# Building the routing table of two mixture-of-experts layers with bf16 one-hots and prefix sums on TensorE

## The chip, the cores and the metric

The kernel runs on one core of a Trainium2 chip. One launch computes the whole network. The metric is the device time of that launch in microseconds (us), the median of a few runs. TensorE is called PE in the rows (PEld is its weight load), VectorE DVE, ScalarE ACT, GpSimd POOL and SyncE SP.

## What is computed

1250 nodes of 768 features go through a graph attention network (three layers, 12, 12 and 1 heads), a mixture of experts, a second graph attention network (two layers, 4 and 1 heads) and a second mixture of experts; each of the four is added to x. Only the two expert layers are touched here. Cut to what matters:

```python
# first expert layer (balanced)
logits = flat @ router_w.T                       # 1250 x 8
probs = softmax(logits); topk_probs, topk_idx = top_k(probs, 2)
importance = probs.sum(axis=0)
running = 1 + 0.1 * (importance - 1) + 0.01
balanced = topk_probs / running[topk_idx]; balanced /= balanced.sum(-1)
h = silu(flat @ w1[e].T); outs = h @ w2[e].T     # 768 -> 256 -> 768, 8 experts
combined = (outs[topk_idx] * balanced).sum()     # two experts a node
# second expert layer
gates = one_hot(top_idx) * top_vals              # softmax probabilities, not renormalised
h = relu(x @ W1[e] + b1[e]); y = h @ W2[e] + b2[e]   # 768 -> 384 -> 768
out = sum_e gates[e] * y[e]
```

## The kernel before

All five engines run one program each, written in order by hand and tied together by semaphores. `N` = 1250 nodes are `T` = 10 tiles of `P` = 125; `EX` = 8 experts; an expert's nodes are packed into tiles of `ST` = 128 rows. A layer of experts (`Moe`, M) is run only for the two experts picked for each node, so before it starts a **routing table** must be made: which node stands in which row of which tile.

The stage around the change, the same in both layers (m0 with `M.balanced`, m1 with `M.bias`):

1. `norm_nodes` in the attention layer's tail normalises the last tile of nodes. TensorE transposes it (L1313) and multiplies with the router (L1301). ScalarE stores every tile of normalised nodes to `xn_rows` in DRAM (L1618, its own DMA queue, q10); each store raises `M.xn_out`.
2. `moe_vector` (L2194 on) takes the 125x80 logits out of PSUM: maximum, difference, exp on ScalarE, sum, reciprocal, product; that is the softmax. Two calls of `pick` (L2216 to L2220) then make the one-hots of the two best experts from the probabilities, and L2224 adds them. Every instruction is followed by a wait for its own semaphore (`step`).
3. TensorE (L1328, L1329) multiplies the sum of one-hots with a strict triangle (how many nodes before this one in its tile) and with ones (how many in the whole tile), f32.
4. VectorE adds these up over the ten tiles, one instruction a tile (L2232), finds each expert's number of tiles (L2237 to L2240), adds those up over the eight experts, one instruction an expert (L2243), and has each pick's slot (L2250, L2251), split into tile and row (L2256 to L2259).
5. It writes two sets of one-hots, `M.in_tile` (125 x 20 x 32, times the node's number, L2260, L2261) and `M.in_row` (125 x 20 x 128, L2264), both f32. Ahead of L2264 it waits for `M.xn_out`. L2264 raises `M.placed`.
6. TensorE multiplies them, 20 matmuls of 125 x 128 by 125 x 32 (L1340), so that `banks[5]` holds the node number for each row (128) and tile (32). VectorE casts it into `M.list` (L2270) and raises `M.listed`.
7. GpSimd waits for `M.listed`, copies a column (L899) and issues an indirect DMA that gathers 128 rows of `xn_rows` into `M.xg` (L901). TensorE transposes these (L1335, `transposes_of`) and the loop over experts and tiles begins (L1353, L1362), with a gather for the next tile in each round (L910).

SyncE's queue (q1) loads the experts' weights: in both layers those of expert 0 ahead of this stage, in m1 those of expert 1 too, in m0 three pieces of the next layer's projection first and expert 1 only after `M.listed`. After the list VectorE computes the gates (the second half of `moe_vector`), in m0 also `add_loops`, and then copies the experts' outputs out of PSUM.

An f32 matmul stands as two instructions in the profile (20 matmuls of L1340 are x40).

## Time and profile before

| | us |
|---|---|
| median of 3 runs | 3188.53 (3185.21 to 3191.78) |
| the profiled execution, its own time | 3190.26 |
| its span | 3188.6 |
| m0: first instruction on the logits to GpSimd's copy of the list | 1604.01 to 1632.76 |
| m1: the same | 2873.97 to 2902.72 |
| TensorE busy in the span | 2831.6 (89%) |
| VectorE busy in the span | 1934.1 (61%) |

Times inside the profile count from the start of the span; the 1.66 us between the span and the execution's own time lie outside of it. A share of busy time says little here: the two stages of the table are 57.5 us, in which TensorE mostly waits for VectorE or VectorE for TensorE. The granted clock of TensorE is given as a share of 2.4 GHz.

### The profile page before, as it was taken

The page shows a single profiled execution, that of the slowest core. Times are in us where ns is not written, and L with a number is a line of the kernel's source. Part 1 is how long each engine was busy: PE and PEld are TensorE (multiplying, and loading weights), DVE is VectorE, ACT ScalarE, POOL GpSimd, SP SyncE. Part 2 cuts the span into 40 slices and gives each one's busy share as a digit, 9 for nine tenths or more (in the row PEclk, how much of TensorE's full clock was granted, in tenths as well). Part 3 has the DMA queues.
Part 4 walks back from the last instruction along what each step waited for, and adds up shares of the span by engine and source line. Part 5 has one row for each costly group of instructions (what it writes and reads, how often), then busy time and mean ns, then how long its engine had stood idle before and what let it go on. Part 6 is the DMA issues. An engine that isn't in the chain of part 4 may idle for free.

```text
span 3188.6 us, 39274 instructions
## 1 busy us (share of the span) xinstructions
PE 2831.6 (89%) x11843; PEld 1873.7 (59%) x11844; DVE 1934.1 (61%) x3795; ACT 1148.6 (36%) x1901; POOL 130.5 (4%) x187
## 2 busy tenths in 40 slices
PE   5996999998789999888968799889999898996993
PEld 4664566665456666554656544478887555565772
DVE  6888999986799999566331234586652334632113
ACT  1223788883268888512023311121121220201110
POOL 0000000000000000000001310000000000000113
PEclk9998999999899999999969899989999999997997
DMA  3000111101011111101145621122213110114536
GB/s 96 20 15 34 61 51 53 51 25 45 32 50 48 48 55 41 45 6 35 54 158 198 196 95 55 44 80 89 81 52 125 39 49 15 35 62 145 188 117 210
DMA packets 81802, 231.05 MB, mean 72 GB/s; under 512 B 14333, under 2 KB 27079, under 8 KB 79177
## 3 DMA queue, kind: packets, MB, share of 16 engines
q1 hardware_dynamic: 58410, 165.02, 14.2%
q0 software_dynamic: 16144, 47.16, 5.0%
q10 hardware_dynamic: 7125, 17.28, 1.6%
q8 instruction: 71, 1.16, 0.2%
q14 instruction: 52, 0.43, 0.0%
HBM read 177.71 MB, written 54.43 MB: 73 GB/s over the span
## 4 chain that ended last, share of the span: by engine, by line
PE 40%; DVE 6%; DMA 5%; issue 2%; ACT 1%; SPq 0%; POOL 0%; ACTq 0%; DVEq 0%; POOLq 0%
PE psum L1209 16%; PE psum L1045 10%; PE psum L1353 5%; PE psum L1362 4%; PE psum L1176 2%; DMA arena<-y_rows,arena 1%; DVE arena L1819 1%; PE psum L1301 1%; DMA arena<-xn_rows,arena 1%; PE psum L1340 1%; DVE arena L1965 1%; DMA arena<-raw 1%; DMA arena<-in_L_w 0%; ACT arena L1650 0%; PE psum L1335 0%
## 5 line engine op out<-in xcount | busy, mean ns | idle before, releaser
L1045 PE MATMUL psum<-arena 128*125 128x384 f32 (+1 forms) x1776 | 639.8, 518 | 4.4 <-ACT arena L1443 4.2
L1238 PE MATMUL psum<-arena 125*65 125x313 f32 (+1 forms) x1920 | 573.9, 431 | 16.2 <-DVE arena L1953 11.1
L1209 PE MATMUL psum<-arena 125*125 125x256 f32 (+3 forms) x2040 | 510.8, 411 | 4.8 <-DVE arena L2028 4.2
L1045 PEld LDWEIGHTS psum<-arena 128*125 128x125 f32 x1776 | 331.0, 189 | 282.2 <-issue 111.6
L1209 PEld LDWEIGHTS psum<-arena 125*125 125x125 f32 x2040 | 381.9, 188 | 123.6 <-DVE arena L2028 4.5
L1238 PEld LDWEIGHTS psum<-arena 125*65 125x65 f32 x1920 | 261.4, 138 | 237.3 <-issue 17.3
L1978 DVE SCALAR_TENSOR_TENSOR arena<-arena,edge_counts 125x625 f32<-125x625 f32 x480 | 381.6, 805 | 26.2 <-ACT arena L1555 26.2
L1229 PE MATMUL psum<-arena,spread 126*125 126x313 f32 x1240 | 380.5, 428 | 4.0 <-DMA arena<-r_rows 1.6
L1542 ACT ACTIVATE arena<-arena,el 125x625 f32<-125x625 f32 x464 | 374.3, 807 | 0.0
L1909 DVE CUSTOM_DVE_ANT_0 arena<-arena,no_edge_bias 125x1250 bf16<-125x1250 f32 x250 | 363.5, 1454 | 1.4 <-DMA arena<-el_rows 0.9
L1229 PEld LDWEIGHTS psum<-arena,spread 126*125 126x125 f32 x1240 | 233.3, 189 | 119.8 <-issue 5.5
L1555 ACT ACTIVATE arena<-psum,el 125x625 f32<-125x625 f32 x310 | 242.1, 781 | 141.5 <-PE psum L1229 127.3
L1819 DVE CUSTOM_DVE_ANT_0 arena<-arena 125x512 bf16<-125x512 f32 (+1 forms) x120 | 93.8, 781 | 193.2 <-ACT arena L1443 179.7
L1531 ACT ACTIVATE arena<-arena,el 125x625 f32<-125x625 f32 x120 | 97.6, 817 | 303.8 <-DVE arena L1965 303.6
L1353 PE MATMUL psum<-arena 128*128 128x128 f32 x1416 | 176.6, 285 | 14.9 <-issue 12.7
L1353 PEld LDWEIGHTS psum<-arena 128*128 128x128 f32 x1416 | 173.6, 201 | 24.5 <-issue 15.9
L1362 PE MATMUL psum<-arena 128*128 128x384 f32 x472 | 164.1, 495 | 15.3 <-ACT arena L1650 13.7
L1443 ACT ACTIVATE arena<-psum 125x384 f32 (+3 forms) x120 | 62.4, 523 | 315.9 <-PE psum L1045 312.1
L2308 DVE TENSOR_TENSOR arena<-psum,arena 128x384 f32<-128x384 f32 x48 | 24.5, 553 | 217.5 <-PE psum L1362 217.5
L1555 ACT ACTIVATE arena<-arena,el 125x625 f32<-125x625 f32 x170 | 136.7, 806 | 29.9 <-DVE arena L2074 16.7
L2012 DVE TENSOR_SCALAR small<-psum 125x1 f32<-125x1 f32 x60 | 9.3, 155 | 215.6 <-PE psum L1209 189.9
L1176 PE MATMUL psum<-arena 125*125 125x384 f32 (+3 forms) x360 | 108.5, 462 | 29.0 <-DVE arena L1981 29.0
(220 smaller groups left out, 2644.3 us busy)
## 6 DMA issues: line engine op xcount, KB each, us to landing
arena<-el_rows SPq DMA_DIRECT2D x49, 610.4 KB
arena<-in_L_ffn_W SPq DMA_DIRECT2D x16, 1152.0 KB, 9.1
y_rows<-arena SPq DMA_DIRECT2D x47, 384.0 KB, 2.6
arena<-r_rows SPq DMA_DIRECT2D x22, 610.4 KB
arena<-in_L_w SPq DMA_DIRECT2D x16, 768.0 KB, 6.2
raw<-arena POOLq DMA_DIRECT2D x38, 250.0 KB, 3.7
arena<-raw SPq DMA_DIRECT2D x8, 1000.0 KB
arena<-in_x SPq DMA_DIRECT2D x20, 375.0 KB
```

Source lines behind the costliest of these rows:

```text
L1045: ins = e.matmul(bank[0:P, 0:w], L.xt[u][:, k, :], L.w_sb[:, k, at:at + w], start=(k == 0), stop=(k == L.KT - 1))
L1176: ins = e.matmul(banks[2 + 2 * d + c][0:P, 0:w], Ph[0][:, s, d * P:(d + 1) * P], (L.zh[u] if L.spill else L.z)[:, s, at:at + w], start=(s ...
L1209: ins = e.matmul(banks[2 + 2 * (j % 2) + c][0:P, 0:w], Ph[half][:, s, d * P:(d + 1) * P], (L.zh[u] if L.spill else L.z)[:, s, at:at + w], ...
L1229: ins = e.matmul(o[:, at:to], spread[:, :], L.r2[half][:, s % 3, at:to], start=True, stop=True)
L1238: ins = e.matmul(o, L.z[:, s, h, :], Ph[half][:, s, at:to], start=(s == 0), stop=(s == T - 1))
L1353: ins = e.matmul(banks[6][:, ci * ST:(ci + 1) * ST], M.w1s[u][:, k, ci * 128:(ci + 1) * 128], M.xgt[:, k, :], start=(k == 0), stop=(k == C ...
L1362: ins = e.matmul(banks[2 + c][:, 0:C // 2], M.ht[:, ci, :], M.w2s[u][:, ci, c * (C // 2):(c + 1) * (C // 2)], start=(ci == 0), stop=(ci == ...
L1542: e.activation(L.r2[half][0:P, s % 3, :], L.erb[u][:, half * HALF:(half + 1) * HALF], ACT.Relu, bias=L.el8[:, s, bass.ds(h, 1)], scale=1.0 ...
L1555: e.activation(L.ex[j % 4], src, ACT.Exp, bias=L.el2[:, s, bass.ds(h, 1)]).then_inc(L.e_ready, 1)
L1819: ins = e.tensor_tensor_reduce(L.sjunk[:, 0:L.D], zt, L.al_b[r][:, h, :], 1.0, 0.0, ALU.mult, ALU.add, L.elr[:, t, r * L.H + h:r * L.H + h ...
L1909: st.add(e.tensor_tensor_reduce(L.junk, L.elb[u], MB[:, t, :], 1.0, -3.0e38, ALU.add, ALU.max, mx[:, t:t + 1]))
L1978: e.scalar_tensor_tensor(out=Ph[half][:, s, :], in0=L.ex[j % 4], scalar=2.0, in1=counts, op0=ALU.min, op1=ALU.mult).then_inc(L.p_ready, 1)
```

## The change

**On VectorE.** The picks are made from the logits, ahead of the softmax; the sum of the one-hots, `M.sel`, is bf16. The difference for exp is taken after the picks, and sum, reciprocal and product of the softmax come only after the table is written. The ten additions over tiles and the eight over experts go: the first is done by TensorE, the second is three shifted additions over a zero-padded row (`M.sums`). Numbers of tiles and the split of a slot are got by adding a large constant that rounds to multiples of 128 (`ROUND`). The one-hots of both picks are multiplied and reduced together (160 wide). The table is bf16: `M.marks` holds three planes of 125 x 20 x 32 (one-hot of the tile, times t = the node's tile, times p = the node's place in it), `M.in_row` stays 125 x 20 x 128 but is written in two halves, each raising `M.placed`. The list is `P` times the first plane's product plus the second's, two instructions. The spans of the experts follow the table and raise `M.placed` a third time. Four small instructions more (L2224 to L2227 of the new file) stand ahead of the wait for the logits.

**On TensorE.** 11 bf16 matmuls in one accumulation group in place of two f32 ones: the triangle over all columns, then ones over the tiles shifted by 1, 2, ... 10, so that each tile's columns end with the count of all before it, and an eleventh group of 8 columns with the totals. The list is 20 bf16 matmuls of 64 columns, in two groups of ten that wait for the first and the second half. The f32 matmul for the importance (m0) is moved behind the list, and the wait for the gates behind the first transposes. SyncE, ScalarE and VectorE wait for `M.placed` to be 3.

In the diff below, `taken(lo, hi)` and `count(lo, hi)` are column ranges of `M.sel` and of `banks[4]`.

```diff
             step(e.memset(M.onesq, 1.0))
+            step(e.memset(M.ones_b, 1.0))
+            step(e.tensor_copy(M.lower_b, M.lower))
+            step(e.memset(M.sums, 0.0))
+            step(e.memset(M.sel[:, T * EX:], 0.0))
             e.wait_ge(M.lg_ready, 1)
-            step(e.tensor_reduce(col[0], lg, AX.X, ALU.max))
-            e.tensor_tensor(g[0], lg, wide(col[0]), ALU.subtract).then_inc(M.exp_in, 1)
-            e.wait_ge(M.exped, 1)
-            step(e.tensor_reduce(col[1], g[0], AX.X, ALU.add))
-            step(e.reciprocal(col[2], col[1]))
-            e.tensor_tensor(g[1], g[0], wide(col[2]), ALU.mult).then_inc(M.probs, 1)
-            e.wait_ge(M.probs, 1)
-            pick(g[1], g[3])
-            step(e.scalar_tensor_tensor(out=flat[4], in0=flat[3], scalar=-2.0, in1=flat[1], op0=ALU.mult, op1=ALU.add))
-            pick(g[4], g[5])
-            e.tensor_tensor(g[7], g[3], g[5], ALU.add).then_inc(M.picked, 1)
+            pick(lg, col[2], g[4])
+            step(e.scalar_tensor_tensor(out=g[3], in0=g[4], scalar=-3.0e38, in1=lg, op0=ALU.mult, op1=ALU.add))
+            pick(g[3], col[0], g[5])
+            e.tensor_tensor(M.sel[:, 0:T * EX], flat[4], flat[5], ALU.add).then_inc(M.picked, 1)
+            e.tensor_tensor(g[0], lg, wide(col[2]), ALU.subtract).then_inc(M.exp_in, 1)
             e.wait_ge(M.counts, 1)
-            step(e.memset(g[2][:, 0, :], 0.0))
-            for t in range(1, T):
-                step(e.tensor_tensor(g[2][:, t, :], g[2][:, t - 1, :], tiles[:, t - 1, :], ALU.add))
...
-            for x in range(1, EX):
-                step(e.tensor_tensor(end[:, x:x + 1], end[:, x - 1:x], tile_n[:, x:x + 1], ALU.add))
...
+            step(e.tensor_scalar(rows_n, n, (ST - 1) / 2, ROUND, ALU.add, ALU.add))
+            step(e.tensor_scalar(rows_n, rows_n, -ROUND, float(ST), ALU.add, ALU.max))
+            for j in range(3):
+                o = end if j == 2 else sums[j + 1][:, pad:pad + EX]
+                step(e.tensor_tensor(o, sums[j][:, pad:pad + EX], sums[j][:, pad - 2 ** j:pad - 2 ** j + EX], ALU.add))
+            step(e.tensor_tensor(first, end, rows_n, ALU.subtract))
...
+            step(e.tensor_tensor(M.marks[:, :, 2, :], wide_s(M.tile, LIST), wide_k(M.steps, 2 * T), ALU.is_equal))
+            step(e.tensor_tensor(M.marks[:, :, 1, :], M.marks[:, :, 2, :], wide_s(M.node[:, 0:2 * T], LIST), ALU.mult))
+            step(e.tensor_scalar(M.marks[:, :, 0, :], M.marks[:, :, 2, :], M.node[:, 2 * T:2 * T + 1], None, ALU.mult))
             for u in range(2):
                 e.wait_ge(M.xn_out[u], 16 + 16 * HT)
-            e.tensor_tensor(M.in_row, wide_s(M.row, ST), wide_k(M.lanes, ST), ALU.is_equal).then_inc(M.placed, 1)
+            for k in range(2):
+                e.tensor_tensor(M.in_row[:, k * T:(k + 1) * T, :], wide_s(M.row[:, k * T:(k + 1) * T], ST), wide_k(M.lanes, T),
+                                ALU.is_equal).then_inc(M.placed, 1)
+            e.tensor_scalar(M.span[0:1, :], M.ends[0:1, :], 1.0 / ST, None, ALU.mult).then_inc(M.placed, 1)
+            e.wait_ge(M.exped, 1)
+            step(e.tensor_reduce(col[1], g[0], AX.X, ALU.add))
+            step(e.reciprocal(col[2], col[1]))
+            e.tensor_tensor(g[1], g[0], wide(col[2]), ALU.mult).then_inc(M.probs, 1)
...
+            e.wait_ge(M.list_ready, 1)
+            step(e.tensor_scalar(M.list_t, banks[5][:, LIST:2 * LIST], float(P), None, ALU.mult))
+            e.tensor_tensor(M.list, banks[5][:, 0:LIST], M.list_t, ALU.add).then_inc(M.listed, 1)
@@ TensorE
-            e.matmul(banks[4][0:P, 0:T * EX], M.lower, M.gflat[7], start=True, stop=True)
-            e.matmul(banks[4][0:P, T * EX:2 * T * EX], M.onesq, M.gflat[7], start=True, stop=True).then_inc(M.counts, 1)
+            ins = e.matmul(count(0, T + 1), M.lower_b, taken(0, T + 1), start=True, stop=False)
+            for j in range(1, T + 1):
+                ins = e.matmul(count(j, T + 1), M.ones_b, taken(0, T + 1 - j), start=False, stop=(j == T))
+            ins.then_inc(M.counts, 1)
...
-            e.wait_ge(M.placed, 1)
             for j in range(2 * T):
-                ins = e.matmul(banks[5][:, 0:LIST], M.in_row[:, j, :], M.in_tile[:, j, :], start=(j == 0), stop=(j == 2 * T - 1))
+                if j % T == 0:
+                    e.wait_ge(M.placed, 1 + j // T)
+                ins = e.matmul(banks[5][:, 0:2 * LIST], M.in_row[:, j, :], listed[:, j, :, :].rearrange("p w k -> p (w k)"),
+                               start=(j == 0), stop=(j == 2 * T - 1))
             ins.then_inc(M.list_ready, 1)
+            if M.balanced:
+                e.wait_ge(M.probs, 1)
+                e.matmul(banks[3][0:P, 0:T * EX], M.onesq, M.gflat[1], start=True, stop=True).then_inc(M.imp_ready, 1)
+            transposes_of(0)
+            e.wait_ge(M.placed, 3)
             e.wait_ge(M.gates, 1)
-            transposes_of(0)
```

The order of instructions on VectorE from the arrival of the counts on, before (line numbers of the old file; `arena` is the one large SBUF tensor, `small` a small one):

```order
L2230 MEMSET arena 125x8
L2232 TENSOR_TENSOR arena<-arena,psum 125x8 x9
L2233 TENSOR_TENSOR arena<-arena,psum 125x8
L2234 TENSOR_TENSOR arena<-arena,psum 125x80
L2237 TENSOR_TENSOR arena<-arena 125x80
L2239 TENSOR_REDUCE arena<-arena 125x8
L2240 TENSOR_SCALAR arena<-arena 125x8
L2241 COPY arena<-arena 125x1
L2243 TENSOR_TENSOR arena<-arena 125x1 x7
L2244 TENSOR_TENSOR arena<-arena 125x8
L2245 CAST arena<-arena 1x8
L2246 CAST arena<-arena 1x8
```

The same place in the new file, on to the split of the slots and the three planes:

```order
L2254 TENSOR_SCALAR arena<-psum 125x8
L2255 TENSOR_SCALAR arena<-arena 125x8
L2258 TENSOR_TENSOR arena<-arena 125x8 x3
L2259 TENSOR_TENSOR arena<-arena 125x8
L2260 TENSOR_TENSOR arena<-psum,arena 125x80
L2261 TENSOR_TENSOR arena<-arena 125x160
L2263 TENSOR_REDUCE arena<-arena 125x20
L2267 TENSOR_SCALAR arena<-arena 125x20
L2268 SCALAR_TENSOR_TENSOR arena<-arena 125x20
L2269 TENSOR_TENSOR arena<-arena 125x20x32
L2270 TENSOR_TENSOR arena<-arena 125x20x32
L2271 TENSOR_SCALAR arena<-arena 125x20x32
```

Where 26 instructions led only to the experts' spans, 12 now lead from the counts to the three planes.

VectorE around the row one-hots and the list, m0, before:

```order
L2260 TENSOR_TENSOR arena<-arena 125x640
L2261 TENSOR_TENSOR arena<-arena 125x640
L2264 TENSOR_TENSOR arena<-arena 125x2560
L2267 TENSOR_TENSOR arena<-arena 125x10 x2
L2268 CAST arena<-arena 125x20
L2270 CAST arena<-psum 128x32
```

and now:

```order
L2275 TENSOR_TENSOR arena<-arena 125x1280 x2
L2277 TENSOR_SCALAR arena<-arena 1x16
L2279 TENSOR_REDUCE arena<-arena 125x10
L2280 RECIPROCAL arena<-arena 125x10
L2281 TENSOR_TENSOR arena<-arena 125x80
L2286 TENSOR_SCALAR arena<-psum 128x32
L2287 TENSOR_TENSOR arena<-psum,arena 128x32
L2289 TENSOR_TENSOR arena<-arena 125x10 x2
```

The spans (L2277) and the rest of the softmax (L2279 to L2281) have moved between the row one-hots and the list, which is the time in which TensorE makes the list; minimum and maximum of the slots (L2289) have moved behind it.

TensorE in m0, from the router to the first transposes, before (rows of the order count an f32 matmul once):

```order
L1301 MATMUL psum<-arena 125x8 x12
L1325 MATMUL psum<-arena 125x80
L1328 MATMUL psum<-arena 125x80
L1329 MATMUL psum<-arena 125x80
L1340 MATMUL psum<-arena 128x32 x20
L1335 MATMUL psum<-ident,arena 128x128 x6
```

and now:

```order
L1342 MATMUL psum<-arena 125x24
L1342 MATMUL psum<-arena 125x16
L1342 MATMUL psum<-arena 125x8
L1356 MATMUL psum<-arena 128x64 x20
L1361 MATMUL psum<-arena 125x80
L1349 MATMUL psum<-ident,arena 128x128 x6
```

The importance matmul (L1325, now L1361) has moved from ahead of the counts to behind the list; ahead of the first row stand the router, L1340 with 88 columns and seven more rows of L1342 (80 to 32 columns).

## Rows read from the trace of the kernel before

**Rows 1.** First line of the page.

```profile
span 3188.6 us, 39274 instructions
```

**Rows 2.** Instructions in order of time, m0: start, length, engine, line, what.

```profile
1604.01 0.24 DVE L2206 TENSOR_REDUCE arena<-psum 125x10 f32<-125x80 f32 x1 [6.38 <-PE psum L1301]
...
1605.66 0.23 DVE L2216 TENSOR_REDUCE arena<-arena 125x10 f32<-125x80 f32 x1
...
1608.69 0.24 DVE L2224 TENSOR_TENSOR arena<-arena 125x80 f32<-125x80 f32 x1
1608.98 0.49 PEld L1328 LDWEIGHTS psum<-arena 125*125 125x125 f32 x2 [2.81 <-DVE arena L2224]
...
1610.18 0.07 DVE L2230 MEMSET arena<- 125x8 f32 x1 [1.25 <-PE psum L1329]
1610.28 1.75 DVE L2232 TENSOR_TENSOR arena<-arena,psum 125x8 f32<-125x8 f32 x9
...
1618.94 0.83 DVE L2260 TENSOR_TENSOR arena<-arena 125x640 f32<-125x640 f32 x1
...
1620.66 2.83 DVE L2264 TENSOR_TENSOR arena<-arena 125x2560 f32<-125x2560 f32 x1
...
1623.54 8.61 PEld L1340 LDWEIGHTS psum<-arena 125*128 125x128 f32 x40 [13.64 <-DVE arena L2264]
...
1632.39 0.19 DVE L2270 CAST arena<-psum 128x32 int32<-128x32 f32 x1 [8.41 <-PE psum L1340]
...
1632.76 0.18 POOL L899 COPY arena<-arena 128x1 int32<-128x1 int32 x1 [1624.98 <-DVE arena L2270]
...
1640.48 1.52 PE L1335 MATMUL psum<-ident,arena 128*128 128x128 f32 x6 [8.20 <-DMA arena<-xn_rows,arena]
```

**Rows 3.** The same view, m1.

```profile
2873.97 0.24 DVE L2206 TENSOR_REDUCE arena<-psum 125x10 f32<-125x80 f32 x1 [6.38 <-PE psum L1301]
...
2902.72 0.18 POOL L899 COPY arena<-arena 128x1 int32<-128x1 int32 x1 [454.89 <-DVE arena L2270]
...
2907.51 1.51 PE L1335 MATMUL psum<-ident,arena 128*128 128x128 f32 x6 [5.26 <-DMA arena<-xn_rows,arena]
```

**Rows 4.** Stretches: length, busy PE, PEld, DVE, ACT, POOL; granted clock; DMA share, GB/s.

```profile
55.00:60.00 5.00, 5.00 (x27) 2.65 (x26) 5.00 (x17) 0.00 (x0) 0.00 (x0) 1.00 0.00 0
1624.00:1626.00 2.00, 2.00 (x11) 2.00 (x11) 0.00 (x0) 0.00 (x0) 0.00 (x0) 0.50 0.00 0
```

**Rows 5.** bf16 weight loads of the graph stage, in order of time, at the full clock.

```profile
60.17 0.19 PEld L996 LDWEIGHTS psum<-arena 125*125 125x125 bf16 x2
```

**Rows 6.** Groups of instructions by line and form: bf16 weight loads; VectorE's one-source instructions.

```profile
L996 PEld LDWEIGHTS psum<-arena 125*125 125x125 bf16 x30 | 3.3, 136 | 0.8
L1725 DVE TENSOR_SCALAR arena<-arena 125x125 bf16<-125x125 int16 x196 | 49.7, 254 | 20.5 <-PE psum L993 17.5 <-issue 2.7
L1726 DVE TENSOR_SCALAR arena<-arena 125x1250 bf16<-125x1250 int16 x196 | 106.6, 544 | 0.0
```

**Rows 7.** DMA queues, stretch 1614.9 to 1615.0: packets, MB, share of 16 engines.

```profile
q10 hardware_dynamic: 1, 0.00, 0.6%
```

**Rows 8.** DMA queues, stretch 2882.0 to 2882.5.

```profile
q10 hardware_dynamic: 1, 0.00, 0.1%
```

**Rows 9.** DMA queues, stretch 2887.5 to 2888.0.

```profile
q1 hardware_dynamic: 4, 0.01, 4.8%
```

**Rows 10.** Queue q1, stretch 1655.25 to 1655.5; then SyncE's store L783 issued at 1653.1.

```profile
q1 hardware_dynamic: 1, 0.00, 0.2%
...
DMA to landing us min/median/max: 2.7/2.7/2.7
```

**Rows 11.** Instructions in order of time, first three tiles of m0.

```profile
1643.10 5.03 PE L1353 MATMUL psum<-arena 128*128 128x128 f32 x24 [1.10 <-ACT arena L1632]
...
1651.47 2.84 PE L1353 MATMUL psum<-arena 128*128 128x128 f32 x24
...
1657.66 2.84 PE L1353 MATMUL psum<-arena 128*128 128x128 f32 x24
```

More of the change, by code:

```diff
@@ L40 @@
 LIST = 32
+ROUND = 1.5 * 2.0 ** 23 * ST
 DECAY_STEP = 1.0 - 0.9
@@ new lines, in moe_vector @@
+            pick(lg, col[2], g[4])
[3 more added lines that the diff above has]
+            e.tensor_tensor(g[0], lg, wide(col[2]), ALU.subtract).then_inc(M.exp_in, 1)
+            e.wait_ge(M.counts, 1)
+            before = banks[4][0:P, 0:T * EX].rearrange("p (t e) -> p t e", t=T)
+            n = banks[4][0:P, T * EX:(T + 1) * EX]
@@ new lines, in moe_vector @@
+            pad = EX // 2
+            sums = [M.sums[:, j * (pad + EX):(j + 1) * (pad + EX)] for j in range(3)]
+            rows_n = sums[0][:, pad:pad + EX]
+            first, end = M.ends[:, 0:EX], M.ends[:, EX:2 * EX]
+            step(e.tensor_scalar(rows_n, n, (ST - 1) / 2, ROUND, ALU.add, ALU.add))
[3 more added lines that the diff above has]
+                step(e.tensor_tensor(o, sums[j][:, pad:pad + EX], sums[j][:, pad - 2 ** j:pad - 2 ** j + EX], ALU.add))
@@ new lines, in moe_vector @@
+            step(e.tensor_tensor(first, end, rows_n, ALU.subtract))
+            step(e.tensor_tensor(g[2], before, first.rearrange("p (o e) -> p o e", o=1).to_broadcast([P, T, EX]), ALU.add))
+            step(e.tensor_tensor(M.above.rearrange("p (k f) -> p k f", k=2), M.taken,
+                                 flat[2].rearrange("p (o f) -> p o f", o=1).to_broadcast([P, 2, T * EX]), ALU.mult))
+            step(e.tensor_reduce(M.slot, M.above.rearrange("p (s e) -> p s e", e=EX), AX.X, ALU.add))
@@ new lines, in moe_vector @@
+            wide_s = lambda a, n: a.rearrange("p (s o) -> p s o", o=1).to_broadcast([P, a.shape[1], n])
+            wide_k = lambda a, m: a.rearrange("p (o k) -> p o k", o=1).to_broadcast([P, m, a.shape[1]])
+            step(e.tensor_scalar(M.tile, M.slot, -(ST - 1) / 2, ROUND, ALU.add, ALU.add))
+            step(e.scalar_tensor_tensor(out=M.row, in0=M.tile, scalar=-ROUND, in1=M.slot, op0=ALU.add, op1=ALU.subtract))
+            step(e.tensor_tensor(M.marks[:, :, 2, :], wide_s(M.tile, LIST), wide_k(M.steps, 2 * T), ALU.is_equal))
@@ L2223, in moe_vector @@
-            pick(g[4], g[5])
-            e.tensor_tensor(g[7], g[3], g[5], ALU.add).then_inc(M.picked, 1)
-            e.wait_ge(M.counts, 1)
-            inside, tiles = [banks[4][0:P, j * T * EX:(j + 1) * T * EX].rearrange("p (t e) -> p t e", t=T) for j in range(2)]
-            n, tile_n, end, first = M.per
-            step(e.memset(g[2][:, 0, :], 0.0))
-            for t in range(1, T):
-                step(e.tensor_tensor(g[2][:, t, :], g[2][:, t - 1, :], tiles[:, t - 1, :], ALU.add))
-            step(e.tensor_tensor(n, g[2][:, T - 1, :], tiles[:, T - 1, :], ALU.add))
@@ L2256, in moe_vector @@
-            step(e.tensor_tensor(above, wide_s(M.slot, MAX_TILES), wide_k(M.steps[:, 1:1 + MAX_TILES], MAX_TILES), ALU.is_ge))
-            step(e.tensor_reduce(M.tile, above, AX.X, ALU.add))
-            step(e.tensor_scalar(M.tile, M.tile, float(ST), None, ALU.mult))
-            step(e.tensor_tensor(M.row, M.slot, M.tile, ALU.subtract))
-            step(e.tensor_tensor(M.in_tile, wide_s(M.tile, LIST), wide_k(M.steps, LIST), ALU.is_equal))
-            step(e.tensor_tensor(M.in_tile, M.in_tile, wide_s(M.node, LIST), ALU.mult))
@@ L2268, in moe_vector @@
             step(e.tensor_copy(M.slot_i, M.tile))
-            e.wait_ge(M.list_ready, 1)
-            e.tensor_copy(M.list, banks[5][:, 0:LIST]).then_inc(M.listed, 1)
             if M.balanced:
-                step(e.tensor_tensor(g[4], g[7], g[1], ALU.mult))
+                step(e.tensor_tensor(flat[3], M.sel[:, 0:T * EX], flat[1], ALU.mult))
                 e.wait_ge(M.imp_ready, 1)
@@ L2284, in moe_vector @@
             else:
-                e.tensor_tensor(g[6], g[7], g[1], ALU.mult).then_inc(M.gates, 1)
+                e.tensor_tensor(flat[6], M.sel[:, 0:T * EX], flat[1], ALU.mult).then_inc(M.gates, 1)
             e.wait_ge(M.gates, 1)
-            for k, taken in enumerate((g[3], g[5])):
-                step(e.tensor_tensor(g[4], g[6], taken, ALU.mult))
-                step(e.tensor_reduce(M.row[:, k * T:(k + 1) * T], g[4], AX.X, ALU.add))
+            step(e.tensor_tensor(M.above.rearrange("p (k f) -> p k f", k=2), M.taken,
+                                 flat[6].rearrange("p (o f) -> p o f", o=1).to_broadcast([P, 2, T * EX]), ALU.mult))
+            step(e.tensor_reduce(M.row, M.above.rearrange("p (s e) -> p s e", e=EX), AX.X, ALU.add))
             picked = [M.row[:, k * T:(k + 1) * T] for k in range(2)]
@@ L2299, in moe_vector @@
                 add_loops(e)
-            e.wait_ge(M.placed, 1)
+            e.wait_ge(M.placed, 3)
             def copy_outputs(g, u):
```

82 lines of the change are left out of this document (39 added, 43 removed).

## The prediction, made before the changed kernel was run

> **What bounds the kernel now.** The page says 89% busy for TensorE, and tempts one to look for matmuls. The change touches two short stages only, so I read those in order of time. From the first instruction on the logits to GpSimd's copy of the list m0 takes 1604.01 to 1632.76 and m1 2873.97 to 2902.72, 28.75 us each [rows 2, 3]. In it one instruction follows another: VectorE alone, then two matmuls, VectorE alone, 20 matmuls, VectorE, GpSimd. Nothing else is under way but transfers. Whatever leaves this chain makes the stage shorter; whatever is moved off it into a wait costs nothing. The reader is to see the pitch of the steps: 11 steps of 80 columns from 1605.66 to 1608.69, 0.275 each; nine of 8 columns in 1.75, 0.199 each. Most of each is fixed cost: 0.24 us for 80 columns, 0.83 for 640, 2.83 for 2560 [rows 2], so 1.04 ns a column on top of some 0.16. TensorE runs at half its clock (0.50 granted, 1.2 GHz) while it makes the list [rows 4]: 40 weight loads in 8.61, 0.215 each, whatever the 32 columns behind them take [rows 2].
>
> I cost the stage against its own execution: 3190.26 us, of which the span is 3188.6 [rows 1]. That is 1.7 above the median of 3188.53, and I carry the difference to the end.
>
> **Picks.** Let A be the first instruction on the logits. The four new setup instructions lie in the 6.38 us that VectorE waits before A [rows 2]; four steps of some 0.2 are under 1 us. Without that cover they would cost that. From A there are 12 steps to `M.sel`: 11 pitches of 0.275, 3.03, and 0.29 more until TensorE starts, as from 1608.69 to 1608.98: A+3.32. Before it was A+4.97, since the softmax stood in front. Saves 1.65.
>
> **Counts.** Two f32 matmuls were 4 weight loads, 0.86, and VectorE went on 1.20 after their start (1610.18 less 1608.98): 0.34 lies around them [rows 2]. Now there are 11 bf16 ones. No bf16 matmul of before runs in this stage; the nearest rows are the loads of the graph stage, at the full clock [rows 4]: two in 0.19, of which one takes 0.137, so a pitch of about 0.055 [rows 5, 6]. At half the clock 0.11, a quarter more than the streaming of the widest (88 columns at 1.2 GHz, 0.073), so loads set it: 11 times 0.11 and 0.34 are 1.55. VectorE goes on at A+4.87. The upper bound is the f32 load's 0.215, which would make 2.37 and cost 1.15 more; nothing makes it less than 0.8, the sum of 528 columns at 1.2 GHz with the 0.34.
>
> **Table.** Six steps of 8 columns at 0.20, 1.20; one of 80, 0.275; a product and a reduction of 160 columns, by the slope 0.33 and a gap of 0.03, 0.72; tile and row of 20 columns, 0.42; two products of 640 with an f32 operand, 0.86 with the gap, 1.72. The third plane is a one-source instruction, bf16 to bf16. Such ones take 0.254 for 125 and 0.544 for 1250 columns from int16 to bf16 [rows 6], 0.26 ns a column, so 0.39 for 640; with its gap 0.42. If three dimensions or the stride between planes forbid this it is 0.86 as its neighbours; I take 0.42, the same kind. Sum 4.75: VectorE stands ahead of the row one-hots at A+9.63, where it was at A+16.65 (1620.66). That is 1613.6 in m0 and 2883.6 in m1.
>
> **The wait that was free.** There it waits for the stores of the normalised nodes. Before, that wait cost nothing. In m0 the stores' queue shares the engines with the weights and still moves a packet in 1614.9 to 1615.0 [rows 7]. A store of 384 KB issued at 1653.13 has its last packet in 1655.25 to 1655.5 and its semaphore 2.7 after its issue, 1655.8: 0.4 behind [rows 10]. So m0 can go on at 1615.3, 1.7 later than VectorE is ready. In m1 that queue's last packet is in 2882.0 to 2882.5 [rows 8], so at 2882.9 at the latest, 0.7 before VectorE comes. The issue of these stores is ahead of A and does not move.
>
> Here the Trainium skill speaks against the change. "DMA: Bandwidth & Descriptors", section "Anatomy of one DMA", puts about 2 us of fixed cost on a DMA, most of it the receipt of the last byte by the target memory, worst in DRAM. An estimate by that page, 2 us behind the last packet, lets m0 go on at 1617.0 and m1 at 2884.5 and saves 2.6 less in all. By this store's rows the part behind the last packet is 0.4.
>
> **Row one-hots and list.** From its start S, 1280 columns take 1.49 by the slope; TensorE starts 0.05 later, as from 1623.49 to 1623.54, at S+1.55. Ten pairs at 0.11 are done at S+2.65, before the second half is written (S+2.95). The other ten run from S+3.00 to S+4.10, and VectorE takes over 0.26 later, as it did at 1632.39 after 40 loads of 0.215: S+4.36. Streaming 64 columns at 1.2 GHz is 0.053, under the load. VectorE has by then done the spans and the softmax's rest, four steps with about 1.0: S+3.95, hidden with 0.4 to spare; were TensorE faster, they would become the bound. The list takes one step more, 0.20, and GpSimd follows at 0.37 as before: S+4.93, where it was S+12.10.
>
> A rule on the weight load: "TensorE: Matmul & The Clock Gate", section "Weight-path perf modes", says that bf16 weights of full 128 columns load about twice as fast. The list's weights have 128, those of [rows 5, 6] 125, so no row shows it. The second ten would take 0.55 less, but VectorE's softmax lets the stage have only 0.4 of it, 0.8 in both layers.
>
> **Sum.** m1: 9.63+4.93 = 14.56 for 28.75, saves 14.2. m0: 1615.3+4.93 = 1620.2 for 1632.76, saves 12.5. Together 26.7.
>
> **Does it arrive?** Behind the list comes the gather: from GpSimd's copy to the transposes 7.7 us in m0, 4.8 in m1 [rows 2, 3]. In m0 it is slower since expert 1's weights start at the same signal; that stays so. In m1 those weights are issued ahead of the table, and q1 ends in 2887.5 to 2888.0 [rows 9]. The new copy is at 2888.5 and the gather behind it, so 0.5 us or more later. Were it to meet them, 2.9 of the saving go. The importance matmul now lies between list and gather: two f32 loads, 0.43, and 0.34 around them, in at least 4.8. The gates are some 12 steps at the pitches above, 3 us behind the list, and end before the transposes; `add_loops` shifts with them. The third `placed` comes at S+3.15, before the list, so neither SyncE nor ScalarE waits for it longer than for the list. The loads of later experts hang on the loop itself, so they move with it. I find nothing fixed in absolute time behind the stage; the whole 26.7 should reach the end.
>
> **Rivals.**
> (a) The bf16 loads pitch as f32 ones, 0.215. For: nothing here shows bf16 at half clock. Against: [rows 5]. m1 loses 1.15 on the counts and 1.75 on the list; m0 only 1.75, since the store holds it. 4.65 less: saves 22.0, 3166.5.
> (b) The store does not hold m0, its semaphore being ahead of the last record. Saves 28.4, 3160.1. Against: the record itself.
> (c) The stores' semaphores come late behind their last packet: at most as late as the whole 2.7 of an undisturbed store [rows 10]. Then m0 goes on at 1617.7, 2.4 later than reckoned, and m1 at 2885.2, 1.6 later: saves 22.7, 3165.8. Against: that store's own 0.4. This is the rule of the Trainium skill's page on DMA above, which by its figure would make 3164.4.
> (d) m1's gather meets the last weights. For: half a microsecond of distance. Saves 23.8, 3164.7.
> (e) It does not arrive: a load of weights or GpSimd's queue turns out to end last at the first expert. The time stays about 3188. Against: expert 0's weights are in long before in both layers, since q1 ends at 2888 even with expert 1's.
> (f) Slower: TensorE's clock. It came back to full between the first and the second tile of m0: 24 matmuls took 5.03, then 2.84, and a tile at the full clock 6.2 (1651.47 to 1657.66) [rows 11]. The work ahead of it is now shorter and in bf16; should the clock stay low for the tiles after it, each doubles. From 4.3 such tiles on the saving is gone; ten of them cost 62 and make 3223.8. Against: the list's 8.6 us of steady loads did not raise it before either, and the transposes and first experts that did are unchanged.
>
> **How the numbers follow.** Forecast 0.63; (a) 0.11, (b) 0.08, (c) 0.05, (d) 0.06, (e) 0.05, (f) 0.02. The forecast is 3190.26 less 26.7 less the 1.7 of the median: 3161.8. The cases (a) to (d) lie between 3160.1 and 3166.5; together with the third plane at full price (0.44 a layer), two of them at once, and a scatter of the runs of 3 us to either side, the range is 3155 to 3173. About 0.2%, 6.4 us, is what can be told from no change. Faster by more: all but (e) and (f) and a remainder, 0.93; the same 0.05; slower 0.02.
>
> **What would show it.** Both stages: copy of the list about 14.6 after A in m1 and 16.2 in m0, TensorE at A+3.3, counts back at A+4.9. VectorE idle 1.7 us ahead of the row one-hots in m0 and not in m1. List matmuls at a pitch of 0.11 in two groups of 1.1 us. Gathers of 7.7 and 4.8 as before. The stretches from the first transposes to the end of each layer as long as before. I am wrong if these stretches grow, above all at a granted clock of 0.50, or if the list waits for VectorE.

## The result, and the profile after

| | before | after |
|---|---|---|
| median, us (first comparison, 4 runs each) | 3188.95 | 3159.73 (3158.8 to 3167.28) |
| ratio, 95% interval | | 0.9914 [0.9896, 0.9933] |
| the same kernels again (15 and 5 runs) | 3189.82 | 3163.49 (3160.6 to 3164.73) |
| ratio | | 0.9917 [0.9904, 0.9931] |
| profiled execution: its time, span | 3190.26, 3188.6 | 3158.8, 3157.1 |

The forecast was 3161.8, within 3155 to 3173. The two comparisons put the gain at 29.2 and 26.3 us, the prediction at 26.7.

The span of the profiled execution fell by 31.5, more than that. Marked off at five points (A is the first instruction on the logits, then GpSimd's copy of the list, then the first transposes of the gathered rows), it divides like this:

| stretch, us | before | after | difference |
|---|---|---|---|
| start to A of m0 | 1604.01 | 1601.42 | -2.59 |
| m0: A to copy | 28.75 | 15.94 | -12.81 |
| m0: copy to transposes | 7.72 | 7.82 | +0.10 |
| transposes of m0 to A of m1 | 1233.49 | 1232.53 | -0.96 |
| m1: A to copy | 28.75 | 13.86 | -14.89 |
| m1: copy to transposes | 4.79 | 4.98 | +0.19 |
| from there to the end | 281.09 | 280.55 | -0.54 |

The two stages gave 27.7. The first 2.6 lie ahead of anything the change touches: a second profile of the unaltered changed kernel has its A of m0 at 1605.66, 4.2 later than this one. So the whole span of one profile measures this change to some 5 us; the stretches of the stages measure it to 0.2 us (15.77 and 13.86 in the second profile).

The 14.89 of m1 divide further, in steps of the chain: 1.65 up to TensorE's start (picks), 0.16 lost while TensorE counts (1.21 to 1.37), 5.69 from the counts to the row one-hots (10.47 to 4.78) and 7.71 from there to the copy (12.10 to 4.39). Fourteen instructions now lead from the counts to the three planes, in the twelve lines of the order above.

The changed kernel in order of time, m0 (columns as in [rows 2]):

```profile
1601.42 0.24 DVE L2234 TENSOR_REDUCE arena<-psum 125x10 f32<-125x80 f32 x1 [5.57 <-PE psum L1315]
...
1604.44 0.24 DVE L2242 TENSOR_TENSOR arena<-arena 125x80 bf16<-125x80 f32 x1
...
1604.74 0.18 PEld L1340 LDWEIGHTS psum<-arena 125*125 125x125 bf16 x1 [3.52 <-DVE arena L2242]
...
1604.80 1.19 PEld L1342 LDWEIGHTS psum<-arena 125*125 125x125 bf16 x10
...
1606.11 0.17 DVE L2254 TENSOR_SCALAR arena<-psum 125x8 f32<-125x8 f32 x1 [1.28 <-PE psum L1342]
...
1610.46 0.39 DVE L2271 TENSOR_SCALAR arena<-arena 125x640 bf16<-125x640 bf16 x1
1612.96 2.89 DVE L2275 TENSOR_TENSOR arena<-arena 125x1280 bf16<-125x1280 f32 x2 [2.12 <-DMA xn_rows<-arena]
...
1617.36 0.18 POOL L913 COPY arena<-arena 128x1 int32<-128x1 int32 x1 [1609.59 <-DVE arena L2287]
```

TensorE starts at A+3.32, as reckoned. The third plane takes 0.39, the value I chose. VectorE then stands still for 2.12, and the row names who ends it: the DMA to `xn_rows`. Before, no row of the stage showed that wait [rows 2]. The stores' queue, q10, in the two stretches 1612.2 to 1612.4 and 1612.4 to 1612.6 of the same trace; there is none after that:

```profile
q10 hardware_dynamic: 2, 0.01, 7.6%
q10 hardware_dynamic: 1, 0.00, 0.3%
```

The last packet is over by 1612.6, VectorE goes on at 1612.96: again some 0.4 to 0.5 behind.

m1, from the third plane on:

```profile
2866.76 0.39 DVE L2271 TENSOR_SCALAR arena<-arena 125x640 bf16<-125x640 bf16 x1
2867.18 2.90 DVE L2275 TENSOR_TENSOR arena<-arena 125x1280 bf16<-125x1280 f32 x2
2868.72 0.56 PEld L1356 LDWEIGHTS psum<-arena 125*128 125x128 bf16 x10 [6.45 <-DVE arena L2275]
...
2870.13 0.56 PEld L1356 LDWEIGHTS psum<-arena 125*128 125x128 bf16 x10 [0.85 <-DVE arena L2275]
...
2870.57 0.24 DVE L2281 TENSOR_TENSOR arena<-arena 125x80 f32<-125x80 f32 x1
2870.99 0.19 DVE L2286 TENSOR_SCALAR arena<-psum 128x32 f32<-128x32 f32 x1 [0.18 <-PE psum L1356]
```

No wait stands ahead of L2275 here. Ten list matmuls take 0.56, not 1.1. TensorE then waits 0.85 for the second half, and the softmax's last instruction (L2281) ends 0.18 before the list is taken over: the cover is nearly used up. The clock in both places (columns as in [rows 4]):

```profile
1604.00:1606.00 2.00, 1.26 (x11) 1.25 (x11) 0.77 (x4) 0.27 (x1) 0.00 (x0) 0.50 0.75 313
2868.00:2871.00 3.00, 1.43 (x20) 1.11 (x20) 2.76 (x7) 0.00 (x0) 0.00 (x0) 0.50 0.30 120
```

Half the clock in both. The loads overlap (one of 125 columns takes 0.23 from its start to its end), so their price in the chain is the pitch, from start to start: 0.107 for those of 125 columns, which is 11 in 1.25, and 0.053 for those of 128 columns in the list. What sets each pitch, the run with padded weights below shows.

### The profile page after: what moved, and what is told of

It reads as the page before. It is cut to its first block, busy times and chain, and to the rows that moved or that the text cites. A ratio compares the mean times of both kernels' runs of the same rounds, so it can differ in the third digit from the quotient of the medians.

```text
span 3157.1 us, 39184 instructions
## 1 busy us (share of the span) xinstructions
PE 2815.2 (89%) x11817; PEld 1858.2 (59%) x11818; DVE 1923.9 (61%) x3755; ACT 1148.5 (36%) x1901; POOL 131.7 (4%) x187
## 4 chain that ended last, share of the span: by engine, by line
PE 40%; DVE 6%; DMA 5%; issue 2%; ACT 1%; POOL 0%; SPq 0%; ACTq 0%; DVEq 0%; POOLq 0%
PE psum L1223 16%; PE psum L1059 11%; PE psum L1374 5%; PE psum L1383 4%; PE psum L1190 2%; DVE arena L1840 1%; DMA arena<-y_rows,arena 1%; DMA arena<-xn_rows,arena 1%; PE psum L1315 1%; DVE arena L1986 1%; DMA xn_rows<-arena 1%; DMA arena<-raw 1%; DMA arena<-in_L_w 0%; ACT arena L1671 0%; PE psum L1349 0%
## 5 line engine op out<-in xcount | busy, mean ns | idle before, releaser
L1374 PE MATMUL psum<-arena 128*128 128x128 f32 x1416 | 176.8, 286 | 15.2 <-issue 13.0
L1374 PEld LDWEIGHTS psum<-arena 128*128 128x128 f32 x1416 | 173.8, 201 | 24.7 <-issue 16.1
```

What stands on the lines that cost most here:

```text
L1374: ins = e.matmul(banks[6][:, ci * ST:(ci + 1) * ST], M.w1s[u][:, k, ci * 128:(ci + 1) * 128], M.xgt[:, k, :], start=(k == 0), stop=(k == C ...
```

## The experiments

Single runs scatter by 5 us and more, so each edit is judged by its stretch in the profile, A to copy in m0 and m1, and its ratio is given beside it.

### One part alone: the picks ahead of the softmax

The kernel before, with the softmax moved out of the chain; as in the change, the importance matmul goes behind the list and the wait for the gates behind the first transposes (left out of the diff):

```diff
-            e.wait_ge(M.exped, 1)
-            step(e.tensor_reduce(col[1], g[0], AX.X, ALU.add))
-            step(e.reciprocal(col[2], col[1]))
-            e.tensor_tensor(g[1], g[0], wide(col[2]), ALU.mult).then_inc(M.probs, 1)
-            pick(g[1], g[3])
+            pick(lg, col[2], g[3])
...
             e.tensor_tensor(M.in_row, ...).then_inc(M.placed, 1)
+            e.wait_ge(M.exped, 1)
+            step(e.tensor_reduce(col[1], g[0], AX.X, ALU.add))
```

> The kernel before with one part of the change: picks on the logits, difference for exp behind them, the rest of the softmax behind the row one-hots, the importance matmul behind the list. My theory: six instructions (1.65 us) leave the chain from the first instruction on the logits to GpSimd's copy of the list, 28.75 to 27.1 in each layer, 3.3 us off the time; the moved instructions lie under the 8.6 us of list matmuls. Rival: what is moved behind the table ends last there (the list or the gates wait for it), and the stretch stays at 28.75 or the gather to the first transposes grows by as much.

27.10 in both layers, 1.65 off each: my theory to the hundredth. The ratio of 0.9997 [0.9988, 1.0007] allows a gain up to 3.8 us and none; it can't show 3.3. In the profile the loop in m0 was also longer, 176.0 against 172.5; more on that below.

### Undone: the counts added up by VectorE

```diff
-            ins = e.matmul(count(0, T + 1), M.lower_b, taken(0, T + 1), start=True, stop=False)
-            for j in range(1, T + 1):
-                ins = e.matmul(count(j, T + 1), M.ones_b, taken(0, T + 1 - j), start=False, stop=(j == T))
+            e.matmul(count(0, T), M.lower_b, taken(0, T), start=True, stop=True)
+            e.matmul(count(T, 2 * T), M.ones_b, taken(0, T), start=True, stop=True).then_inc(M.counts, 1)
```

and the ten additions over tiles on VectorE as before the change.

> The changed kernel with the counts added up over the ten tiles by VectorE again, 2 bf16 matmuls in place of 11. My theory: TensorE's part falls from 1.37 to about 0.6 us, VectorE's grows by 12 instructions, 2.4 us: 1.6 more in each layer. In m1 the stretch goes from 13.86 to 15.4. In m0 VectorE is held by the stores of the nodes 2.1 us anyway, so 1.6 of that wait is used up and the stretch stays at 15.9. Rival: the m0 gap is not the stores but something that moves with VectorE; then m0 grows by 1.6 too, to 17.5.

m1 15.36, 1.5 more; m0 16.05, 0.1 more. In m0 VectorE was ready 1.5 later and used up most of the wait (the row ends with its window, so it shows the first half alone):

```profile
1613.63 0.39 DVE L2274 TENSOR_SCALAR arena<-arena 125x640 bf16<-125x640 bf16 x1
1614.75 1.49 DVE L2278 TENSOR_TENSOR arena<-arena 125x1280 bf16<-125x1280 f32 x1 [0.73 <-DMA xn_rows<-arena]
```

0.73 of waiting in place of 2.12. So the accumulation on TensorE is worth 1.5 us in m1 (VectorE 2.36 less, TensorE 0.87 more) and next to nothing in m0 as the kernel stands. The ratio, 0.9914 [0.9897, 0.993], is that of the changed kernel; 1.6 us can't be seen there.

### Undone: the table in bf16

```diff
-            M.marks = carve(at, P, T * PLANES * LIST).bitcast(BF16).rearrange("p (s w k) -> p s w k", s=2 * T, w=PLANES)
+            M.marks = carve(at, P, 2 * T * PLANES * LIST).rearrange("p (s w k) -> p s w k", s=2 * T, w=PLANES)
-            M.in_row = carve(Z_AT, P, T * ST).bitcast(BF16).rearrange("p (s k) -> p s k", s=2 * T)
+            M.in_row = carve(Z_AT, P, 2 * T * ST).rearrange("p (s k) -> p s k", s=2 * T)
```

> The changed kernel with the table (three planes and row one-hots) in f32, all else as it is, the counts still bf16. My theory: each list matmul becomes two instructions with a weight load of 0.215 at half the clock, 0.43 a matmul against 0.055 now; ten take 4.3 us, the second ten start late, and VectorE takes the list over some 10.4 us after the start of the row one-hots, not 3.8: 6.6 more in each layer, m1 13.9 to 20.5, m0 15.9 to 22.5, 13 us on the time. That would make the bf16 table nearly half of the gain. Rival: the gain is VectorE's shorter chain and the overlap of the two halves; then no more than 2 us each.

m0 22.62, m1 20.71: 6.7 and 6.85 more. Ratio 0.996 [0.9946, 0.9974], median 3176.31, so 12.8 above the higher of the changed kernel's medians and 16.6 above the lower. m1's list:

```profile
2878.64 0.55 DVE L2271 TENSOR_SCALAR arena<-arena 125x640 f32<-125x640 f32 x1
2879.23 2.90 DVE L2275 TENSOR_TENSOR arena<-arena 125x1280 f32<-125x1280 f32 x2
2880.78 8.61 PEld L1356 LDWEIGHTS psum<-arena 125*128 125x128 f32 x40 [6.62 <-DVE arena L2275]
...
2889.71 0.19 DVE L2286 TENSOR_SCALAR arena<-psum 128x32 f32<-128x32 f32 x1 [6.85 <-PE psum L1356]
```

8.61 for 40 loads, the figure of before [rows 2], though 64 columns follow each and not 32: in f32 the loads alone count. VectorE is no faster for writing bf16: 2.90 for both halves in either type. The type matters on TensorE, and on VectorE only for the third plane (0.55 against 0.39). This one type change is nearly half of the gain.

### The wait for the stores, moved

```diff
-            for u in range(2):
-                e.wait_ge(M.xn_out[u], 16 + 16 * HT)
             for k in range(2):
                 e.tensor_tensor(M.in_row[:, k * T:(k + 1) * T, :], ...).then_inc(M.placed, 1)
...
+            for u in range(2):
+                e.wait_ge(M.xn_out[u], 16 + 16 * HT)
             e.wait_ge(M.placed, 3)
```

> The changed kernel with VectorE's wait for the stores of the normalised nodes moved from ahead of the row one-hots to ahead of the copies of the experts' outputs. My theory: the 2.1 us that VectorE idles in m0 go, the stretch falls from 15.9 to 13.9 as in m1; m1 stays. GpSimd waits for the same stores before its gather, but they land 2 us ahead of the list. 2.1 us off the time. Rival: the gather in m0 then takes over the wait, and the first transposes come no earlier.

m0 13.87 and m1 13.87, the gather 7.73 after the copy: the wait is gone, nothing took its place in the stage. That shows that the 2.1 us were the stores. But the median, 3160.56, did not move, and the profile says where they were given back: the loop over tiles in m0 (first transposes to last second product) took 175.1, not 171.7. The fifth tile of the changed kernel, and then of this one:

```profile
1660.41 0.84 PE L1349 MATMUL psum<-ident,arena 128*128 128x128 f32 x6 [2.87 <-DMA arena<-xn_rows,arena]
...
1661.09 2.75 PE L1383 MATMUL psum<-arena 128*128 128x384 f32 x8
```

```profile
1660.94 1.51 PE L1349 MATMUL psum<-ident,arena 128*128 128x128 f32 x6 [3.49 <-DMA arena<-xn_rows,arena]
...
1662.25 4.92 PE L1383 MATMUL psum<-arena 128*128 128x384 f32 x8
```

and the stretches around them, in the same order:

```profile
1660.00:1666.00 6.00, 5.59 (x35) 4.57 (x36) 1.02 (x2) 2.36 (x4) 1.15 (x2) 1.00 0.39 135
```

```profile
1660.00:1666.00 6.00, 5.06 (x12) 3.37 (x13) 0.00 (x0) 2.36 (x4) 1.15 (x2) 0.50 0.35 115
```

In both TensorE waits for a gather that shares the engines with the weights of a later expert. At the end of the 2.87 us the granted clock was still 1.00; at the end of the 3.49 it was 0.50, and the transposes and the second product took nearly twice as long. The fifth and the sixth tile together took 18.6 in place of 15.2. Another 0.7 went in the first tile (7.9 in place of 7.1), where the clock came back to full later behind the first transposes: its 24 first products took 5.46, not 4.69. Only the loss in the first tile is what rival (f) of the prediction describes, and for a part of one tile, not for ten; that the clock falls a second time is in none of the rivals.

The length of the wait does not tell by itself whether the clock has fallen. The same transposes in the second profile of the kernel with all edits, and in that of the changed kernel (both further below):

```profile
1657.50 1.51 PE L1349 MATMUL psum<-ident,arena 128*128 128x128 f32 x6 [2.77 <-DMA arena<-xn_rows,arena]
```

```profile
1664.68 0.84 PE L1349 MATMUL psum<-ident,arena 128*128 128x128 f32 x6 [3.10 <-DMA arena<-xn_rows,arena]
```

After 2.77 us they ran at half the clock (1.51), after 3.10 at the full one (0.84). What decides it stays open.

### Weights of the counts padded to 128 columns

```diff
-            M.lower_b = carve(at, P, 64).bitcast(BF16)[:, 0:P]
-            M.ones_b = carve(at + 64, P, 64).bitcast(BF16)[:, 0:P]
+            M.lower_b = carve(at, P, 64).bitcast(BF16)
+            M.ones_b = carve(at + 64, P, 64).bitcast(BF16)
```

> The changed kernel with the two bf16 weights of the counts padded from 125 to 128 columns with zeros and ones. In the changed kernel the 11 loads of 125 columns run at a pitch of about 0.11, the 20 of 128 columns of the list at 0.055, at the same clock. My theory: the number of columns decides; the counts fall by 0.6 us, m1 from 13.86 to 13.25, m0 unchanged since the stores hold it (its wait grows from 2.1 to 2.7). Rival: it is the moving side or the accumulation over shifted columns that sets 0.11; then nothing changes.

m1 13.17, 0.69 less; m0 16.08, held by the stores.

```profile
2860.89 0.10 PEld L1340 LDWEIGHTS psum<-arena 125*128 125x128 bf16 x1 [3.52 <-DVE arena L2243]
...
2860.91 0.54 PEld L1342 LDWEIGHTS psum<-arena 125*128 125x128 bf16 x10
```

The same eleven loads in 0.56, not 1.25. All else, the moving columns and the shifted accumulation, is as it was, so the number of columns of the weights decides: TensorE and VectorE's start behind it take 0.68 for 1.37. What is left is no longer the load. Two stretches of L1342 alone (busy PE, PEld; granted clock; DMA share, GB/s):

```profile
2860.95:2861.15 0.20, 0.20 (x4) 0.20 (x5) 0.50 1.03 407
2861.20:2861.40 0.20, 0.20 (x10) 0.20 (x7) 0.50 1.08 430
```

The matmuls follow each other ever faster: their starts are 0.073, 0.066, 0.060 apart and so on down to 0.027, while the moving columns fall from 88 by eights to 32; that is one column in 0.83 ns, at 1.2 GHz. With weights of 125 columns the pitch was 0.107 from first to last, whatever moved behind them. By the same 0.83 ns the 64 moving columns of a list matmul make 0.053, the pitch found there. So 0.107 is the price of a load of 125 columns, 0.05 is that of 64 moving columns, and a load of 128 costs no more than 0.027. The Trainium skill states the rule in "TensorE: Matmul & The Clock Gate", section "Weight-path perf modes": full 128 columns, not f32, about twice as fast. The time of one load from start to end agrees (0.23 on average for 125 columns, 0.13 for the 128 of the list); the pitch fell more than that, to a quarter or less.

### The row one-hots in one instruction

```diff
-            for k in range(2):
-                e.tensor_tensor(M.in_row[:, k * T:(k + 1) * T, :], wide_s(M.row[:, k * T:(k + 1) * T], ST), wide_k(M.lanes, T),
-                                ALU.is_equal).then_inc(M.placed, 1)
+            e.tensor_tensor(M.in_row, wide_s(M.row, ST), wide_k(M.lanes, 2 * T), ALU.is_equal).then_inc(M.placed, 2)
```

> The changed kernel with the row one-hots written in one instruction of 2560 columns, so that no list matmul runs beside it. My theory: TensorE starts 1.4 us later and then has 20 pairs at 0.055, so the list comes 0.5 later in each layer: m1 14.35, m0 16.4. Rival, as my prediction had it with pairs at 0.11: ten of them are 1.1, and it would come about 1.1 later.

m1 14.39 (0.53 more), m0 16.30 (0.36 more, with the stores 0.1 earlier by chance). The split is worth half a microsecond a layer, what ten matmuls at 0.053 are.

### The first gather ahead of expert 1's weights

```diff
-                e.wait_ge(M.listed, 1)
+                e.wait_ge(M.xg_in, 16)
             load_w(1, 1)
```

> The changed kernel with SyncE's load of expert 1's weights in m0 held until the first gather has landed, not only until the list is there. My theory: the gather no longer shares the engines with the weights; from GpSimd's copy to the transposes 7.8 falls to 5.0 as in m1, and 2.8 us come off the time, as expert 1 is needed only some 18 us later. Rival: expert 1's weights (1.5 MB, 4 to 6 us) or the piece behind them then come late, and the loop gives it back.

Copy to transposes in m0 4.93, not 7.82: 2.9 gone there. Median 3160.33, nothing gained: the loop took 174.8 in place of 171.7 and gave it back. Half of my theory held, and the rival had the effect right: a slower first tile (8.0 against 7.1) and slower fifth and sixth ones (17.4 against 15.2 together), with the clock again partly low. The first tile shows a part of the rival's cause. Its transposes for the second tile now wait for their gather, which they did not in the changed kernel:

```profile
1631.86 0.85 PE L1349 MATMUL psum<-ident,arena 128*128 128x128 f32 x6 [1.11 <-DMA arena<-xn_rows,arena]
```

From 1626 to 1629 the queue of the weights (q1) alone filled the engines, and this gather's packets (q0) moved only from 1629 on. Held back from the first gather, the weights of expert 1 met the second.

### All of it

The edits of the last kernels but the unsplit one, and the rest of the softmax moved behind the list:

```diff
-            e.wait_ge(M.exped, 1)
-            step(e.tensor_reduce(col[1], g[0], AX.X, ALU.add))
-            step(e.reciprocal(col[2], col[1]))
-            e.tensor_tensor(g[1], g[0], wide(col[2]), ALU.mult).then_inc(M.probs, 1)
...
             e.tensor_tensor(M.list, banks[5][:, 0:LIST], M.list_t, ALU.add).then_inc(M.listed, 1)
+            e.wait_ge(M.exped, 1)
+            step(e.tensor_reduce(col[1], g[0], AX.X, ALU.add))
```

> The changed kernel with the edits of the runs that move a wait or pad weights (no wait for the stores, counts of 128 columns, gather first), and with the rest of the softmax moved behind the list. My theory: m0 15.9 to 13.2, m1 13.9 to 13.2, and the m0 gather 2.8 shorter, 6 us off the time in all. Rival: the parts cover each other, or the softmax behind the list delays the gates past the first transposes, and less than 4 us come off.

13.15 in both layers, gather 4.90: the stages as expected. Median 3158.44, ratio 0.9908 [0.9891, 0.9925]: 1.3 below the changed kernel's first median, not 6.

### The same kernels again

> The changed kernel once more, unaltered, to tell what of a profile's differences is the run. In the runs so far the two stages agree with my theory to 0.3 us, but the loop over tiles in m0, from the first transposes to the last second product, took 171.7 in the changed kernel and 175.1 to 176.0 in two others, with TensorE's granted clock low some 10 us longer, part of it at 35 to 45 us into the loop. My theory: that is the run's, not the edit's, and a second profile of the same kernel can show 171 or 175, while the stages stay at 15.9 and 13.9. Rival: it follows from the edit (how early the stage ends); then this run repeats 171.7 within 0.5.

> The kernel with all four edits once more, unaltered, beside the changed kernel on the same chip. Its stages were 13.15 in both layers, its gather in m0 4.9 in place of 7.8: 6.4 us less than the changed kernel, of which the medians (3158.44 to 3159.73) showed 1.3. My theory: the 6 us arrive in the mean, and scatter of the runs hides them; this median should lie 3 to 6 below that of the changed kernel. Rival: the loop in m0 gives back what the stage saves (173.8 in place of 171.7), and the two medians agree within 2.

> The kernel before once more, unaltered. My theory: the stages are 28.75 in both layers to 0.1, and the loop in m0 may be 171 or 175 us here too; the ratio is 1.000. Rival: the loop repeats 172.5 and so belongs to the kernel.

Here my theory fell. Stages: 15.77 and 13.86 (changed), 13.14 and 13.13 (all edits), 28.73 and 28.72 (before). The loop in m0:

| kernel | first profile | second |
|---|---|---|
| before | 172.5 | 171.6 |
| changed | 171.7 | 171.3 |
| all edits | 173.8 | 174.2 |
| counts of 128 columns; unsplit | 170.6; 171.4 | |
| counts on VectorE; table in f32 | 173.3; 174.0 | |
| picks only; wait moved; gather first | 176.0; 175.1; 174.8 | |

The three kernels that were profiled twice repeat to 0.9 us, while kernels differ by up to 5.4. As far as three pairs of profiles can show it, the loop's length goes with the kernel and not with the run, though no edit touches the loop's matmuls. A part of it can be placed. In eight profiles the granted clock falls to 0.50 at 35 to 37 us into the loop, and there the fifth and sixth tile together take 16.4 to 18.7 us; in the other six (before and changed, both times; counts of 128 columns; table in f32) it does not, and they take 15.0 to 15.4. That is not the whole: the unsplit kernel is among the eight with a loop of 171.4, the f32 table among the six with 174.0. Why a kernel falls on one side was not isolated.

The totals do separate the kernel with all edits: 3155.81 against 3163.49 on the same chip, and over all runs, on several chips, a mean of 3156.2 (8 runs) against 3162.2 (9 runs), 5.9 less, with 2.5 to 9.3 as the 95% interval. Stages and gather (2.79, 0.73 and 2.92) promised 6.4, and less the 2 to 3 of its loop 3.4 to 4.4; the runs can't tell these apart. It beats both kernels: 0.989 [0.9875, 0.9905] to the one before.

### All edits but the gather first

```diff
-                e.wait_ge(M.xg_in, 16)
+                e.wait_ge(M.listed, 1)
```

> The kernel with all four edits less one: expert 1's weights in m0 again start with the list, not behind the first gather. My theory: the stages stay at 13.15 in both layers, the first gather takes 7.7 again in place of 4.9, and the first tile of the loop is up to 1 us shorter, so the time is about 2 us above the kernel with all four (3155.8 on its second run). Rival: the loop returns from 174 to 171.5 and the two are equal, so holding the weights back was worth nothing.

Stages 13.15, gather 7.78, loop 173.7. Median 3157.82 (3156.17 to 3161.49), ratio 0.9899 [0.9881, 0.9916]; mean 3158.3 against 3156.2. That is the direction and size of my theory, but the runs scatter by more: whether holding the weights back is worth 2 us stays open.

## Why the prediction was right, and where it was not

- **Chain.** That both stages are one serial chain and that time taken from them arrives held. 27.7 left the stages, the medians show 26.3 and 29.2. Tested one by one were the picks, the counts, the type of the table, the split and the wait for the stores. Of the 5.69 between counts and row one-hots run "counts added up by VectorE" shows 2.36; the other 3.3, the shorter way to spans, slots and planes, stand on the rows alone and were not undone by a run.
- **Picks.** A+3.32 reckoned and found; the part alone is worth 1.65 a layer (27.10 for 28.75).
- **Counts.** A+4.87 reckoned, A+4.69 found. The loads have the pitch reckoned, 0.107 for 0.11; what lies around the eleven is 0.19 and not the 0.34 of the f32 ones. Two slips beside it: 0.11 is half more than the 0.073 of the widest matmul, not a quarter, on which nothing hangs; and the floor of 0.8 was too high, as the padded weights took 0.68.
- **Table.** A+9.63 reckoned, 9.45 and 9.47 found; from the counts on 4.76 and 4.78 for 4.75. The choice of 0.42 for the third plane was right.
- **The wait for the stores.** Named ahead, with its layer. It is 2.1, not 1.7, since VectorE came 0.2 earlier and the stores 0.2 later from A. Moving the wait removed it, which shows the cause.
- **The list.** This is the term that was mis-sized, and the sum's only real miss. The prediction had pairs at 0.11 and GpSimd at S+4.93; they run at 0.053, and GpSimd starts at S+4.39. It took loads of 125 columns as the price of loads of 128. With these the load no longer sets the pitch; the 64 moving columns do, by the 0.053 that the prediction had put under the load. The Trainium skill's rule (the section cited above) stood in the prediction beside it with 0.4 a layer, as the softmax would hold the rest; measured are 0.54, as the softmax was done at S+3.63 and not at S+3.95 and so did not hold it. m1 is 13.86 for 14.56 by these 0.54 and the 0.16 by which the row one-hots came earlier; m0 15.94 for 16.2, the 0.54 less some 0.25 of later stores.
- **Rivals.** (a) fell with the pitches; (b) with the wait of 2.12, (c) with the 0.4 to 0.5 us between last packet and VectorE in m0. The 2 us that (c) takes from the Trainium skill, "DMA: Bandwidth & Descriptors", section "Anatomy of one DMA", are there a fit for DMAs of the gpsimd path; these stores went by a hardware queue, and the measurement decides. (d): the gather of m1 took 4.98 and, in the second profile, 4.80 for 4.79, at most 0.2 and no 2.9; (e) fell. (f) does not show in the changed kernel, where the loop stayed at 171.7. In the kernel with the wait moved the clock did come back later in the first tile, at a cost of 0.7 us and not of whole tiles; the larger loss, the clock's second fall in the fifth tile, is another case, for which neither the prediction nor the runs have an account.
- **The rest of the span.** The prediction took the stretches outside the stages as unchanged. The one ahead of A moved by 2.6 in one profile and by 4.2 between two of the same kernel; with a smaller gain, the span would have misled.

## What to carry to other kernels

In a serial stage between two loops count the steps and their pitch, not the busy share: on VectorE 0.24 us for 80 columns against 0.17 for 8 means that fewer instructions are the gain, and whatever the next engine doesn't need (here the softmax) belongs behind its handover. Ask at each step what else the shortened chain now meets: the wait for stores cost nothing as long as VectorE came late. One-hots and small integers are exact in bf16, and as TensorE's weights they are worth the change even where they are tiny, above all padded to 128 columns, from where on the moving columns are the next bound; and judge edits of a few us by the stretch they touch, since the rest of the launch moves by as much.

## What was not expected of the hardware

- At a granted clock of 0.50 bf16 weight loads of 125 columns have a pitch of 0.107 us, whatever moves behind them (88 to 8 columns). Padded to 128 columns they no longer bound: the pitch goes down with the moving columns from 0.073 to 0.027 (11 loads in 1.25 and 0.56, the same kernel but for the padding). f32 loads of 128 columns have 0.215, two to a matmul, with 32 or 64 columns behind them. A list matmul so costs 0.053 in bf16 and 0.43 in f32.
- At the same gather of the same loop TensorE waited 2.7 to 3.8 us in every profile; in eight of fourteen the granted clock fell to 0.50 in that wait or within some 1.3 us behind it, and the two tiles there took 1 to 3.6 us longer. A wait of 2.77 ended at half the clock, one of 3.10 at the full one, so its length alone does not decide. Savings of 2 to 3 us ahead of that loop (wait moved, gather first) were given back in it, in kernels whose loop has the same matmuls.
